# Small VectorE steps moved to GpSimd, ScalarE and PSUM operands in a four-block graph network, with all orders planned anew

### Which function is being tuned?

```python
# block 0, layers 0 and 1 (DIGCN); temper = sqrt(384)
u = h @ h.T / temper
delta = softmax(u) * adj
attn = delta / (delta.sum(-1) + 1e-10)
ctx = (attn * upper) @ (h @ wl.T + b_l) + diag(attn)[:, None] * (h @ ws.T + b_s) + (attn * lower) @ (h @ wr.T + b_r)
h = relu(layernorm(ctx, eps=1e-12) * g + beta)
# block 1, layer 2 (HEADS): 12 heads, scores + beta * adj, masked where adj is 0, softmax, probs @ v
# block 2, layers 3 and 4 (DIRECTED)
u = (h @ (h @ W_left.T).T / temper) * triu(adj) + (h @ (h @ W_right.T).T / temper) * triu(adj, 1).T
e = exp(u) * adj
attention = e / (e.sum(2) + 1e-10)
ctx = attention @ (h @ W_lin.T + b_lin)
h = relu((ctx - mean) / (std(ddof=1) + 1e-3) * ln_a + ln_b)
# block 3, layer 5 (HEADS): 12 heads, scores * 384**-0.5 + adj, softmax, probs @ v, then @ Wo.T + bo
```

### Which lines change?

The layer norm's small steps (`xv`, `xn`, `cv`, `z0`, `zr`, `zn`) leave VectorE for GpSimd, with a new negated mean (`xm`, `cm`), and the reciprocal `zr` becomes a power of -1. `un`, `sm2` (layers 0 and 1 only; in 3 and 4 the epsilon starts the sum), `sm4` and `sn` become ScalarE activations. `ub` goes from GpSimd to VectorE. The exponentials are written back into PSUM and `sm1` reads them there; `dg` reads the transposed attention in PSUM. The first layers of blocks 0 and 2 lose `zg` and `zo` on GpSimd: their weight and bias are applied by ScalarE (`Tg`) to the transposed rows in PSUM, where they are one value a partition. The scale of the layer norm's output moves into `Th` and `Tl`, and the relu into `ln` or `Tg`. The order of all five lists (DMA queue, TensorE, ScalarE, VectorE, GpSimd) and the PSUM banks of the TensorE steps are new. The removed VectorE branches and the lists are cut here.

```diff
-ROWS = {0: ("bl", "bs", "br", "gain", "offset"), 1: ("bl", "bs", "br", "gain", "offset"), 2: ("bv",),
-        3: ("bh", "gain", "offset"), 4: ("bh", "gain", "offset"), 5: ("bv", "bo")}
-SCALED = {0: 5, 1: 3, 2: 0, 3: 3, 4: 1, 5: 1}
+ROWS = {0: ("bl", "bs", "br"), 1: ("bl", "bs", "br", "gain", "offset"), 2: ("bv",),
+        3: ("bh",), 4: ("bh", "gain", "offset"), 5: ("bv", "bo")}
+SCALED = {0: 3, 1: 3, 3: 1, 4: 1, 5: 1}
...
     if base == "u":
-        return "ue" if s in DIGCN else "ua"
+        return "sm1"
+    if base == "A":
+        return "dg" if s in DIGCN else "Al"
...
-                if kind in ("xp", "cp"):
-
-                    gp.wait_ge(done[("xv" if kind == "xp" else "cv")], nth[("xv" if kind == "xp" else "cv"), s, p])
-                    k = int(kind == "cp" and s in DIRECTED)
-                    last = nc.gpsimd.tensor_tensor(rstd[:, p, :], var_e[:, p, :], power[:, k, :], ALU.pow)
+                if kind in ("xv", "cv"):
+
+                    of_part = {"xv": "xa", "cv": "ca"}[kind]
+                    gp.wait_ge(done[of_part], nth[of_part, s, p])
+                    last = nc.gpsimd.tensor_scalar(var_e[:, p, :], mv[:, p, :, 1],
+                                                   LN_EPS if kind == "xv" else L0_EPS * (SA * SH) ** 2, None, ALU.add)
+                    last.then_inc(done[kind], 1)
+                elif kind in ("xp", "cp"):
+
+                    if kind == "cp" and s in DIRECTED:
+                        gp.wait_ge(done["ca"], nth["ca", s, p])
+                    else:
+                        gp.wait_ge(done[kind[0] + "v"], nth[kind[0] + "v", s, p])
+                    root = (mv[:, p, :, 1], power[:, 1, :]) if kind == "cp" and s in DIRECTED else (var_e[:, p, :], power[:, 0, :])
+                    last = nc.gpsimd.tensor_tensor(rstd[:, p, :], *root, ALU.pow)
+                    last.then_inc(done[kind], 1)
+                elif kind == "z0":
+                    gp.wait_ge(done["cp"], nth["cp", s, p])
+                    last = nc.gpsimd.tensor_scalar(var_e[:, p, :], rstd[:, p, :], (D / (D - 1.0)) ** 0.5, L2_EPS,
+                                                   ALU.mult, ALU.add)
+                    last.then_inc(done["z0"], 1)
+                elif kind == "zr":
+                    gp.wait_ge(done["z0"], nth["z0", s, p])
+                    last = nc.gpsimd.tensor_tensor(scale_s[:, p, :], var_e[:, p, :], power[:, 2, :], ALU.pow)
+                    last.then_inc(done["zr"], 1)
+                elif kind in ("xm", "cm"):
+
+                    of_part = {"xm": "xa", "cm": "ca"}[kind]
+                    gp.wait_ge(done[of_part], nth[of_part, s, p])
+                    last = nc.gpsimd.tensor_scalar(nmean[:, p, :], mv[:, p, :, 0], -1.0, None, ALU.mult)
+                    last.then_inc(done[kind], 1)
+                elif kind in ("xn", "zn"):
+
+                    scale_of = "xp" if kind == "xn" else "cp" if s in DIGCN else "zr"
+                    mean_of = "xm" if kind == "xn" else "cm"
+                    gp.wait_ge(done[scale_of], nth[scale_of, s, p])
+                    gp.wait_ge(done[mean_of], nth[mean_of, s, p])
+                    by = scale_s[:, p, :] if scale_of == "zr" else rstd[:, p, :]
+                    last = nc.gpsimd.tensor_tensor(shift[:, p, :], nmean[:, p, :], by, ALU.mult)
                     last.then_inc(done[kind], 1)
...
-                elif kind == "ub":
-
-                    gp.wait_ge(done["ua"], nth["ua", s, p])
-                    last = nc.gpsimd.tensor_tensor(e_s[:, p, :, :], e_s[:, p, :, :], at[:, p, :, :], ALU.add)
-                    last.then_inc(done["ub"], 1)
...
-                elif kind == "un":
-                    v.wait_ge(done["um"], nth["um", s, p])
-                    last = nc.vector.tensor_scalar(nmax[:, p, 1, :], nmax[:, p, 0, :], U_SCALE, None, ALU.mult)
-                    last.then_inc(done["un"], 1)
...
+                elif kind == "ub":
+
+                    v.wait_ge(done["ua"], nth["ua", s, p])
+                    u = of("u", s, p)[:, 0:2 * J * P].rearrange("p (j w i) -> p j w i", j=J, w=2)
+                    last = nc.vector.tensor_tensor(u[:, :, 0, :], u[:, :, 0, :], at[:, p, :, :], ALU.add)
+                    last.then_inc(done["ub"], 1)
...
                 elif kind == "sm1":
                     v.wait_ge(done["ue"], nth["ue", s, p])
                     v.wait_ge(adj_loaded[p], 16)
-                    for g in range(J):
-                        last = nc.vector.tensor_tensor_reduce(at[:, p, g, :], e_s[:, p, g, :], adj_s[:, p, g, :], 1.0,
-                                                              0.0, ALU.mult, ALU.add, zsum[:, p, 1, g:g + 1])
+                    step, start = (1, 0.0) if s in DIGCN else (2, SUM_EPS)
+                    for g in range(J):
+                        at_col = g * step * P
+                        last = nc.vector.tensor_tensor_reduce(at[:, p, g, :], of("u", s, p)[:, at_col:at_col + P],
+                                                              adj_s[:, p, g, :], 1.0, start, ALU.mult, ALU.add,
+                                                              zsum[:, p, 1, g:g + 1])
                     last.then_inc(done["sm1"], 1)
...
                 elif kind == "sm3":
-                    v.wait_ge(done["sm2"], nth["sm2", s, p])
-                    last = nc.vector.reciprocal(zsum[:, p, 3, :], zsum[:, p, 2, :])
+                    of_sum = "sm2" if s in DIGCN else "sm1"
+                    v.wait_ge(done[of_sum], nth[of_sum, s, p])
+                    last = nc.vector.reciprocal(zsum[:, p, 3, :], zsum[:, p, 2 if s in DIGCN else 1, :])
                     last.then_inc(done["sm3"], 1)
...
                 elif kind == "dg":
 
-                    v.wait_ge(done["sm4"], nth["sm4", s, p])
+                    v.wait_ge(done["Al"], nth["Al", s, p])
                     v.wait_ge(ident_ready, 1)
                     for g in range(J):
-                        last = nc.vector.tensor_tensor_reduce(e_s[:, p, g, :], at[:, p, g, :], ident[:, :], SA, 0.0,
+                        last = nc.vector.tensor_tensor_reduce(e_s[:, p, g, :], of("A", s, p)[:, g * P:(g + 1) * P],
+                                                              ident[:, :], SA, 0.0,
                                                               ALU.mult, ALU.add, diag[:, p, g:g + 1])
                     last.then_inc(done["dg"], 1)
                 elif kind == "Al":
...
-                elif base == "sn":
-                    v.wait_ge(done["ma"], nth[f"ma{j}", s, p])
-                    last = nc.vector.tensor_scalar(max_h[:, p, j, 1, :], max_h[:, p, j, 0, :], -1.0, LN_SA, ALU.mult,
-                                                   ALU.add)
-                    last.then_inc(done["sn"], 1)
...
+                elif kind == "Tg":
+
+                    act.wait_ge(done["T"], nth["T", s, p])
+                    act.wait_ge(b_loaded, 32)
+                    k = 2 + 2 * FIRST.index(s - 1)
+                    for c in range(C):
+                        rows_c = of("T", s, p)[:, c * J * P:(c + 1) * J * P]
+                        last = nc.scalar.activation(rows_c, rows_c, ACT.Relu, bias=cols[:, k + 1, c:c + 1],
+                                                    scale=cols[:, k, c:c + 1])
+                    last.then_inc(done["Tg"], 1)
                 elif kind == "Th":
-                    act.wait_ge(done["T"], nth["T", s, p])
-                    last = hi_part(flat3(hT_hi[:, p, :, :, :]), of("T", s, p)[:, 0:J * D], 1.0, ACT.Relu)
+                    turned_by = "T" if s in NORMED else "Tg"
+                    act.wait_ge(done[turned_by], nth[turned_by, s, p])
+                    last = hi_part(flat3(hT_hi[:, p, :, :, :]), of("T", s, p)[:, 0:J * D], SH)
                     last.then_inc(done["Th"], 1)
...
+                elif kind == "un":
+                    act.wait_ge(done["um"], nth["um", s, p])
+                    last = nc.scalar.activation(nmax[:, p, 1, :], nmax[:, p, 0, :], ACT.Copy, scale=U_SCALE)
+                    last.then_inc(done["un"], 1)
                 elif kind == "ue" and s in DIGCN:
 
                     act.wait_ge(done["un"], nth["un", s, p])
                     for g in range(J):
-                        last = nc.scalar.activation(e_s[:, p, g, :], of("u", s, p)[:, g * P:(g + 1) * P], ACT.Exp,
-                                                    bias=nmax[:, p, 1, g:g + 1], scale=U_SCALE,
+                        u = of("u", s, p)[:, g * P:(g + 1) * P]
+                        last = nc.scalar.activation(u, u, ACT.Exp, bias=nmax[:, p, 1, g:g + 1], scale=U_SCALE,
                                                     accum_out=zsum[:, p, 0, g:g + 1])
                     last.then_inc(done["ue"], 1)
                 elif kind == "ue":
                     act.wait_ge(done["ub"], nth["ub", s, p])
-                    last = nc.scalar.activation(e_s[:, p, :, :], e_s[:, p, :, :], ACT.Exp)
```

(151 more changed lines are left out.)

### Where does the old version spend its time?

How to read it: one execution, slowest core, us unless ns; L and a number is a source line. 1 busy time by engine, 2 the same in 40 slices (tenths; PEclk the granted TensorE clock), 3 DMA queues, 4 the chain that set the end, 5 groups by cost and what they waited for, 6 DMA issues and landing times.

```text
span 391.1 us, 9053 instructions; the slowest of 8 cores (383.3 to 391.1 us)
## 1 busy us (share of the span) xinstructions
PE 343.6 (88%) x3440; PEld 251.1 (64%) x3440; DVE 314.7 (80%) x1037; ACT 241.1 (62%) x490; POOL 254.1 (65%) x205
## 2 busy tenths in 40 slices
PE   0969999979999889878999989999999598879697
PEld 0637656646667657657777868768787376557464
DVE  3776897767898697898884787568779989998975
ACT  2557444414336489778999464464664589978851
POOL 3126486774798877878969664567637474776840
PEclk9998999989999969969999999999999789979799
DMA  7991222010202005974469312202100025485974
GB/s 185 282 255 35 97 77 62 3 61 0 82 0 62 0 3 126 174 143 95 80 146 134 91 60 63 62 1 62 42 1 2 1 28 70 69 132 77 138 160 144
DMA packets 59035, 32.31 MB, mean 83 GB/s; under 512 B 51696, under 2 KB 55920, under 8 KB 58992
## 3 DMA queue, kind: packets, MB, share of 16 engines
q1 hardware_dynamic: 58992, 31.73, 37.0%
HBM read 17.57 MB, written 1.57 MB: 49 GB/s over the span
## 4 chain that ended last, share of the span: by engine, by line
PE 40%; DVE 21%; ACT 4%; issue 3%; POOL 2%; DMA 1%; SPq 0%; DVEq 0%
PE psum L917 12%; PE psum L918 12%; PE psum L919 12%; DVE scores L740 6%; PE psum L945 3%; DVE abs_h L753 2%; DVE p_lo L529 2%; ACT scores L888 1%; DVE hT_lo L583 1%; DVE w_lo L529 1%; DMA stage_w<-weights 1%; DVE work L603 1%; ACT work L812 1%; POOL x_cur L464 1%; POOL er L508 1%
## 5 line engine op out<-in xcount | busy, mean ns | idle before, releaser
L917 PE MATMUL psum<-w_hi,hT_hi 128*128 128x384 f16 x264 | 88.7, 336 | 7.7 <-DVE work L603 3.2
L918 PE MATMUL psum<-w_lo,hT_hi 128*128 128x384 f16 x264 | 88.4, 335 | 0.0
L919 PE MATMUL psum<-w_hi,hT_lo 128*128 128x384 f16 x264 | 88.3, 334 | 0.0
L917 PE MATMUL psum<-hT_hi,w_hi 128*128 128x256 f16 x288 | 81.4, 283 | 4.2 <-DVE hT_lo L583 3.7
L918 PE MATMUL psum<-hT_lo,w_hi 128*128 128x256 f16 x288 | 81.3, 282 | 0.0
L919 PE MATMUL psum<-hT_hi,w_lo 128*128 128x256 f16 x288 | 81.1, 282 | 0.0
L508 POOL TENSOR_TENSOR er<-scores,er 128x512 f16<-128x512 f32 x48 | 55.0, 1160 | 21.3 <-ACT er L801 21.1
L888 ACT ACTIVATE scores<-scores,max_h 128x128 f32<-128x128 f32 x192 | 59.6, 389 | 3.9 <-DVE abs_h L753 2.6
L502 POOL TENSOR_TENSOR p_lo<-work,p_hi 128x768 f16<-128x768 f32 x24 | 40.2, 1675 | 17.9 <-ACT p_hi L801 17.9
L442 POOL TENSOR_TENSOR work<-work,row 128x768 f32<-128x768 f32 x16 | 31.4, 1963 | 28.2 <-ACT work L812 28.2
L801 ACT ACTIVATE p_hi<-work 128x768 f16<-128x768 f32 x32 | 26.6, 837 | 37.1 <-DVE work L603 24.7
(11 more groups left out here) (122 smaller groups left out, 891.2 us busy)
## 6 DMA issues: line engine op xcount, KB each, us to landing
stage_w<-weights SPq DMA_DIRECT2D x19, 576.0 KB, 4.2
row<-rows SPq DMA_DIRECT2D x2, 960.0 KB, 9.5
x_cur<-x SPq DMA_DIRECT2D x4, 384.0 KB, 8.0
out<-work SPq DMA_DIRECT2D x8, 192.0 KB, 2.0
row<-rows SPq DMA_DIRECT2D x2, 576.0 KB, 3.8
eT<-er SPq DMA_TRANSPOSE x48, 3.3
adj_s<-adj SPq DMA_DIRECT2D x4, 128.0 KB, 7.5
lower<-adj_T SPq DMA_DIRECT2D x4, 128.0 KB, 6.6
```

Of the source, the lines that this page charges most:

```text
L917: nc.tensor.matmul(dst, lhs[0], rhs[0], start=first, stop=False)
L918: nc.tensor.matmul(dst, lhs[0], rhs[1], start=False, stop=False)
L919: return nc.tensor.matmul(dst, lhs[1], rhs[0], start=False, stop=last)
```

### How long did it take before?

| | value |
|---|---|
| time, median of 3 runs | 391.86 us (391.35 to 391.91) |
| profiled execution | 392.83 us, span of its slowest core 391.1 us |
| TensorE busy | 343.6 us, 88% |
| VectorE busy | 314.7 us, 80% |
| ScalarE busy | 241.1 us, 62% |
| GpSimd busy | 254.1 us, 65% |
| chain that ended last, by engine | TensorE 40%, VectorE 21%, ScalarE 4%, GpSimd 2% |

### Faster or slower?

Faster: a run takes 4.5% less time than it did.

The change makes the kernel faster: 374.8 us against 391.9 us, ratio of the runs 0.9551 (95% interval 0.9511 to 0.9592), some 17 us. In three of its six runs two or four cores were granted a lower clock (0.91 to 0.92 in the mean) and the kernel took 392.6 to 393.3 us; these runs are left out of the ratio.

What follows compares the result with a forecast made beforehand. It took TensorE to bound 220 to 300 us and chains mostly through VectorE steps the last 90 us. From 391.9 us, 5.5 us at the end and 2 us before 220 us gave 384.5 us, range 376 to 392.

Steps and rivals of the forecast that it cites:

- From 220 to 300 us TensorE leaves no room: Middle stretch: TensorE busy 38.6 and all 40.0 of two 40 us windows; nothing done to VectorE shortens it.
- At the end 9 us of VectorE work go, 5 to 6 us become time: Last 90 us, VectorE nearly full: about 9 us of its work go, half to two thirds of it as time.
- Before 220 us, 1 to 3 us: Before 220 us, where TensorE idles some 27 us: shorter norm tail in layers 0 and 3, freer VectorE, 1 to 3 us.
- 40 us leave VectorE: VectorE's whole load: about 43 us taken off, `ub` returning eight times at 0.4 us; about 40 us net of 315.
- The rival: tiny GpSimd steps in an in-order queue would delay every norm: GpSimd queue: four to six serial steps make each norm 1 or 2 us later; about 395 us; slower given 0.16.
- the 45 us that were forecast: GpSimd: loses some 31 us of steps, gains over a hundred tiny ones, about 45 us; stays below 75% busy.

### Why was the prediction right in direction and wrong in size?

The forecast was 384.5 us with a range of 376 to 392; the kernel took 374.8 us, 4.5% less than the 391.9 us before. The chance of 0.79 lay on the right side, the gain was over twice the 7.4 us of the sum, and the time lies 1.2 us under the range.

**Main cause of the measured outcome.** The steps moved, the tail of the first layers' norms was shortened, and the orders were planned for both; the gain needs all of it together. With the new engine assignment and the short tail in the old orders (and the results of `u` in SBUF) the kernel took 390.9 us, with the old steps in the new orders 451.9 us (434.5 and 438.0 us on two cores that were granted more of the full clock), with all of it 374.8 us. In the new orders, putting only the small steps back on VectorE gave 396.9 us, 21 us by the ratios; putting only the norms' weight and bias back on GpSimd cost some 34 us on the four cores whose clock allows the comparison (401.9 to 407.2 us against 366.9 to 373.1 us). Within the 21 us, as much VectorE work that nobody waits for (VectorE busy 311.6 us against 314.2 us) gave 387.0 us. So roughly 12 of the 21 us are the load of the VectorE queue, and 9 us are that the steps stand in the kernel's own chains and are held there; the place in the chain and the holding were not parted. What the PSUM operands bring alone was not measured either.

What the gain consists of is seen in TensorE, core 3, beside the mean time from the end of a norm's statistics to the start of its application over 32 norms:

| kernel | time, us | statistics to application, us | TensorE idle, us | at half clock, us |
|---|---|---|---|---|
| before | 391.9 | 5.26 | 43.6 | 23.9 |
| new engines, old orders | 390.9 | 5.34 | 50.3 | 10.2 |
| new, small steps on VectorE | 396.9 | 5.02 | 52.9 | 30.7 |
| new, VectorE loaded off the chain | 387.0 | 4.25 | 46.9 | 17.1 |
| changed kernel | 374.8 | 4.13 | 36.1 | 10.2 |

Idle time is counted to the last matmuls. The norm's chain is shorter where the small steps left VectorE in the new orders (5.02 to 4.13 us), but it does not set the time: two kernels whose lists had been sorted by fixed durations had 4.40 and 4.44 us and took 421.9 and 411.3 us. In the old orders the moves did not shorten the chain at all. The power and the shift took 0.98 us of its 5.34 us (1.06 us before), and in the other 4.4 us the engine that was to run the next step was busy for 3.5 us.

**"From 220 to 300 us TensorE leaves no room."** Right. From the last transpose of layer 3 to the first of layer 5, 63.3 us before became 64.2 us on core 3, with TensorE busy for all but 0.2 us of it.

**"At the end 9 us of VectorE work go, 5 to 6 us become time."** Right in size, and in part by luck. From the first transpose of layer 5 to the last matmuls 93.2 us became 88.4 us, 4.8 us less, and VectorE's busy time in it fell by 8.1 us (85.3 to 77.2). Of the 4.8 us, 3.9 are busy time of TensorE (78.3 to 74.4 us), which was at half clock for 20.5 us of this stage before and 6.8 us after; its idle time fell by 0.9 us. The prediction had no term for the clock. That the moves pay at the end holds with either order: in the old orders this stage took 86.8 us, and with the small steps back in the new ones 94.1 us.

**"Before 220 us, 1 to 3 us."** This term, for a shorter norm tail in layers 0 and 3 and a freer VectorE, is the step that failed: it was sized at 2 us in the sum and measured 9.3 us. That is the lead at the last transpose of layer 3, though the first transpose came 2.2 us later. The prediction saw 27 us of TensorE idle time before 220 us, of which 10 stay, and let 2 of the other 17 go; no row stood behind that share. On core 3 the idle time between the first transpose and that landmark fell from 19.1 to 10.1 us. In the new orders both levers were needed for it: the landmark, 214.5 us in the changed kernel and 223.8 before, came at 232.0 us with the small steps back on VectorE and at 233.9 us with the weight and bias back on GpSimd. In the old orders, with both levers, it came at 228.9 us, so the term rests on the orders, for which the prediction had no price.

**The means were not prices.** The forecast that 40 us leave VectorE was nearly right (314.7 to 277.8 us). But a mean of 381 ns for a shift on the slowest core was, on core 3, a median of 154 ns and a maximum of 1766 ns. On core 3 some 21 of the 34 us that left were VectorE held while a GpSimd instruction ran. The end of the holding is not the gain by itself: with the new engines in the old orders it fell from 25.6 to 3.6 us as well, and the time by 2 us. The Trainium skill, "SBUF — State Buffer", section "Who interferes with whom", says that a VectorE instruction with two SBUF inputs, or in a two-port mode, and a GpSimd instruction that reads SBUF exclude each other, and that the one issued later waits for the whole of the other. The trace agrees: `dg` with two SBUF inputs took up to 1903 ns, and reading the attention from PSUM at most 292 ns.

**The clock was left out of the sum.** Core 3 spent 23.9 us at half clock before and 10.2 us after. Half of the difference, 6.8 us, is the most that it gives back if TensorE is busy throughout; its busy time on that core fell by 5.7 us (336.7 to 331.0 us) at equal work, and its idle time by 7.5 us (43.6 to 36.1). These are the 13.3 us between the two spans of core 3 (383.3 and 370.0 us). Core 3 was the fastest core of the profiled execution before, so 13.3 us is less than a usual core gained: over 25 runs of the kernel before, taken beside the experiments, and 3 of the changed one, the median core took 386.8 and 370.0 us and the slowest core 390.8 and 373.1 us, and the mean granted clock of all cores rose from 0.962 to 0.986.

**The rival: tiny GpSimd steps in an in-order queue would delay every norm.** It did not happen in the planned orders, where the chain fell to 4.13 us. GpSimd's extra was 27.8 us by the sum of its groups (means, variances, shifts, scales), not the 45 us that were forecast, and its busy time fell to 241.3 us. In the old orders the chain did not grow by the rival's microsecond or two either (5.26 to 5.34 us), but TensorE's idle time rose from 43.6 to 50.3 us and nearly the whole gain was gone. The prediction gave one number to the moves and none to the orders. For the moves alone, which came to 390.9 us, its 384.5 us was 6.4 us too low; for moves and orders together it was 9.7 us too high.

**The weight and bias on transposed rows.** Putting them back on GpSimd in the new orders gave 424.5 us, and spans of 401.9 to 407.2 us on the four cores with the higher clock; TensorE waited 25.7 us for them on core 3. How much they bring in orders made for either form stays open, as no such pair of orders was run.

### What carries over to other kernels?

Look at minimum, median and maximum of a small VectorE group before its mean is taken as a price: a maximum of ten times the median beside long GpSimd instructions is a sign that the step is held. Here a PSUM operand (1903 ns at most became 292) or another engine freed it. Less holding shortens a kernel only where something waits for VectorE: here its end was worth next to nothing in the old orders. A move of steps between in-order queues and the orders of those queues are one change; measured apart, here, one half was worth 2 us and the other lost over 45 us. For a change that closes idle stretches of TensorE, add what the granted clock gives back, and look at several cores: in one execution of the changed kernel they spent between 6.8 and 18.0 us at half clock.

### What did the runs show of the hardware that was not expected?

- VectorE instructions that take 0.13 to 0.28 us alone took up to 1.9 us beside GpSimd, 25.6 us in 26 instructions on one core of the kernel before, 56.4 us in 61 with the same steps in lists that had been sorted by fixed durations.
- A reciprocal of one SBUF operand, two elements wide, was not held in any of 104 places (168 ns at most on core 3), though 76 of them ran beside a GpSimd instruction. The Trainium skill, "SBUF — State Buffer", section "Who interferes with whom", says that a VectorE instruction with at most one SBUF input, outside the two-port modes, does not contend with GpSimd; the trace agrees. The reciprocal's price with size is steep: 128x2 took 156 ns and 128x256 took 1741 ns.
- On GpSimd a step of two elements a partition took 0.19 to 0.28 us in the mean of its groups, a power 0.70 to 0.83 us.
- The clock fell to its lower level (1.2 GHz) after a stretch with little work. On core 3 before, TensorE was busy 1.36 of 4 us from 296 us, and the next 7 us were granted 0.51:

```profile
296.00:300.00 4.00, 1.36 (x40) 0.95 (x41) 3.89 (x16) 1.62 (x3) 0.86 (x1) 1.00 0.00 0
300.00:307.00 7.00, 4.81 (x19) 2.73 (x17) 7.00 (x39) 4.77 (x11) 4.32 (x3) 0.51 0.00 1
```

The Trainium skill, "TensorE: Matmul & The Clock Gate", section "What's actually happening", puts it as "the default state is throttled, and activity releases the throttle"; these two rows agree.

- A granted clock of 0.81 appeared too, in long stretches: 151.6 us on core 3 of the old steps in the new orders, and 157.6 us on core 6 with the weight and bias back on GpSimd, but none on core 3 of that same execution.
